# Graph attention with layer norm on 8 cores: the wa row product signalled by itself, the adjacency issue behind it, s1's product moved, a turn between the halves

## The chip, the cores and the metric
One Trainium2 chip, all 8 cores, each with 512 of the 4096 item rows; nothing passes between cores. The metric is device time in microseconds of the slowest core. A core has TensorE (PE, matmul), VectorE (DVE), ScalarE (ACT), GpSimd (POOL) and SyncE (SP); each runs its own list of instructions in order, and they wait for each other on semaphores. DMA transfers are asked for from SP, ACT and POOL.

## The reference
```python
Wh = x @ W;  We = ent @ W
scores = (Wh @ a1)[:, None] + (We @ a2)[None, :]
e = where(scores > 0, scores, 0.2 * scores)
e = where(adj > 0, e, -9e15)
h = softmax(e, axis=1) @ ent + x
out = layernorm(x + elu(h))        # x: 4096 x 64, ent: 4096 x 64, adj: 4096 x 4096 int32, about 2 ones a row
```

## The kernel before
The 4096 entities lie in 32 tiles of 128 (partitions); a core's 512 items lie along the free dimension. Scores need only two vectors: `s1` of the items and `s2` of the entities, since W a1 and W a2 are found first from `wa` (W transposed beside a1 and a2). The 32 tiles form five groups of 4, 4, 8, 8, 8 (`GROUPS`); the adjacency comes in seven loads of 4, 4, 4, 4, 8, 4, 4 tiles (`LOADS`), cast from int32 to bf16 on the way.

**Loads.** ACT asks for entity piece 0 (8 tiles), SP for `wa`, the entity pieces 1 to 3 (10, 10, 4 tiles) and `xt` (items transposed). POOL waits for entity piece 0 (L269), asks for adjacency load 0, waits for entity piece 1 (L272) and asks for the other six (L273). SP asks for `xr` once load 0 has landed.

**Head.** TensorE warms up with matmuls whose result nobody reads (`warm(n)`, L589, 512 columns bf16). Then two products of `wa`: L600 puts the row W a2 on all partitions (into bank `aux`), L601 the column W a1 (also into `aux`), and the second signals for both. VectorE takes the column (L292), then for each entity piece multiplies (L296) and sums (L301) into `s2`; ScalarE sums piece 1. L422 takes the largest absolute value, TensorE spreads it (L608), and a chain of small vector instructions makes from it a scale of 128 levels. L611 and L612 are the products of the wa column with `xt`, into the banks `top` and `s1p`. For each entity tile, VectorE or ScalarE lays a thermometer of levels (`thermo`, L304, L492).

**Group by group.** VectorE turns an adjacency load into walls (L309: a huge number where there is no edge). TensorE counts, per item and level, how many walls stand (`count_all` L625 for the totals, `count_levels` L636). ScalarE finds the levels reached (L498), TensorE turns them into a bound of the row's maximum (`level_row`, L648 to L654), ScalarE copies it (`low_row`, L505), VectorE finishes it (`m_row`, L321). So the softmax runs without a second pass.

**Tile by tile.** m_wall = m_row + wall (VectorE L329 for even tiles, POOL L278 for odd ones), z (VectorE L340), prob = exp (ScalarE L541), sums over entities (TensorE L681, for the last group L693 in two halves of the items, the halves of the last tiles separately). A finished group's sums are copied by ScalarE (L515), turned by TensorE (L717), and added by VectorE (L357) after ScalarE has rescaled the older ones (L525). At the end ScalarE copies each half of the last group (L563), TensorE turns it (L705), and VectorE and ScalarE add, divide, apply elu and the norm.

The order is written by hand: tuples of slots say at which tile a step stands in an engine's list. `COPY_SLOT` is ScalarE's copy of a group's sums (behind that tile's prob), `TURN_SLOT` TensorE's turn, `WALL_SLOT` the walls of a load on VectorE: load 2 at tile 0, load 3 at tile 2. `HALF_TILES = 5` says that the last five tiles' first halves are summed ahead of their second halves.

Of the kernel before, what the change touches and what calls it, by code (L numbers as in the profile page):

```python
# [5 lines left out]
ALU = mybir.AluOpType  # L6
# [6 lines left out]
P = 128  # L13
ALPHA = 0.2
# [19 lines left out]
REACHED_SLOT = (-1, -1, 3, 10, 16)  # L34
LOW_SLOT = (-1, 0, 4, 11, 18)
RESCALE_SLOT = (-1, 2, 9, 17, 24)
COPY_SLOT = (6, 14, 20, 27)
TURN_SLOT = (8, 15, 22, 27)
SCALE_SLOT = (-1, 11, 19, 26)
TAKE_SLOT = (-1, 18, 24)  # L40
BARE_SLOT = 22
# [3 lines left out]
ENT_TILES = 4  # L45
ENT_EARLY = 4
HALF_TILES = 5
WARM = (5, 3, 2, 3, 3)


def gat_layernorm(nc, adj_t, x_t, x_rows, ent_rows, w_a, out):
    F = x_t.shape[0]
# [4 lines left out]
    G = len(GROUPS)  # L57
# [28 lines left out]
    with ExitStack() as ctx:  # L86
# [6 lines left out]
        def sem(name):  # L93
            return ctx.enter_context(nc.semaphore(name))

        s1p = ps("s1p", [P, N_I])
        numer = [ps(f"numer{n}", [P, N_I]) for n in range(2)]
        absent = ps("absent", [P, N_I])
        lev = ps("lev", [P, N_I])
        turned = ps("turned", [P, N_I])  # L100
        aux = ps("aux", [P, N_I])
# [19 lines left out]
        xt = sb("xt", [F, N_I], F32)  # L121
        wa = sb("wa", [F, F + 2], F32)
        wa_col = sb("wa_col", [F, 1], F32)
# [42 lines left out]
        ent_loaded = [sem(f"ent_loaded{n}") for n in range(NP)]  # L166
# [8 lines left out]
        steps_made = sem("steps_made")  # L175
        consts_made = sem("consts_made")
        x_less_made = sem("x_less_made")
        wa_mm = sem("wa_mm")
        wa_col_made = sem("wa_col_made")
        s1p_mm = sem("s1p_mm")  # L180
# [80 lines left out]
        @block.gpsimd  # L261
        def _(pool):
            nc.gpsimd.memset(ident[:, :], 0.0).then_inc(ident_zero, 1)
            pool.wait_ge(ident_zero, 1)
            nc.gpsimd.affine_select(out=ident[:, :], in_=ident[:, :], compare_op=ALU.not_equal, fill=1.0, base=0,
                                    pattern=[[-1, P]], channel_multiplier=1).then_inc(ident_made, 1)
            nc.gpsimd.iota(steps_row[:, :], [[1, LEVELS]], base=0, channel_multiplier=0,
                           allow_small_or_imprecise_dtypes=True).then_inc(steps_made, 1)
            pool.wait_ge(ent_loaded[0], 16)  # L269
            for v in range(NL):  # L270
                if v == 1:
                    pool.wait_ge(ent_loaded[1], 16)  # L272
                pool.dma_start(tile_of(adj, LOAD_AT[v], LOADS[v]), tile_of(adj_t, LOAD_AT[v], LOADS[v])).then_inc(adj_loaded[v], 16)  # L273

            for t in BY_POOL:
                pool.wait_ge(m_wall_by_dve, BY_DVE.index(t - 1) + 1)
                pool.wait_ge(walls_made, LOAD_OF[t] + 1)
                nc.gpsimd.tensor_tensor(m_wall[:, t % YR, :], m_row[:, GROUP_OF[t] % 2, :], tile_of(wall, t),  # L278
                                        ALU.add).then_inc(m_wall_by_pool, 1)

        @block.vector
        def _(dve):
# [5 lines left out]
            dve.wait_ge(ident_made, 1)  # L288
            nc.vector.tensor_copy(ident_bf[:, :], ident[:, :]).then_inc(ident_bf_made, 1)

            dve.wait_ge(wa_mm, 1)
            nc.vector.tensor_scalar(wa_col[:, :], aux[0:F, 0:1], 1.0 - ALPHA, None, ALU.mult).then_inc(wa_col_made, 1)  # L292

            def multiply(n):
                dve.wait_ge(ent_loaded[n], 16)
                nc.vector.tensor_tensor(ent_wa[:, PIECE[n], :], ent[:, PIECE[n], 0:F],  # L296
                                        aux[:, F:2 * F].unsqueeze(1).to_broadcast([P, PIECES[n], F]), ALU.mult).then_inc(ent_wa_made, 1)

            def add_up(n):
                dve.wait_ge(ent_wa_made, n + 1)  # L300
                nc.vector.tensor_reduce(s2[:, PIECE[n]], ent_wa[:, PIECE[n], :], AX_X, ALU.add).then_inc(s2_made, 1)  # L301
# [114 lines left out]
            for n in range(NP):  # L416
                multiply(n)
                if n != SUMMED_BY_ACT:
                    add_up(n)
            dve.wait_ge(s2_made, NP - 1)  # L420
            dve.wait_ge(s2_by_act, PIECES[SUMMED_BY_ACT])
            nc.vector.tensor_reduce(end[:, :], s2[:, :], AX_X, ALU.max, apply_absolute_value=True).then_inc(end_made, 1)  # L422
# [64 lines left out]
        def _(act):  # L487
# [51 lines left out]
            for t in range(TILES):  # L539
# [5 lines left out]
                for g in range(1, G):  # L545
# [6 lines left out]
                    if g < G - 1 and t == SCALE_SLOT[g]:  # L552
                        scale_sums(g)
                if t in COPY_SLOT:
                    copy_sums(COPY_SLOT.index(t))
                for n, at in enumerate(LEVELS_SLOT):
# [29 lines left out]
        def _(pe):  # L586
            def warm(n):
                for _ in range(n):
                    nc.tensor.matmul(numer[1][:, :], ones_bf[:, :], ones_bf[:, :].unsqueeze(1).to_broadcast([P, N_I // P, P]),  # L589
                                     start=True, stop=True)  # L590
# [6 lines left out]
            pe.wait_ge(consts_made, 4)  # L597
            warm(WARM[0])
            pe.wait_ge(w_loaded, 16)
            nc.tensor.matmul(aux[:, F:2 * F], wa[:, F + 1:F + 2].to_broadcast([F, P]), wa[:, 0:F], start=True, stop=True)  # L600
            nc.tensor.matmul(aux[0:F, 0:2], wa[:, 0:F], wa[:, F:F + 2], start=True, stop=True).then_inc(wa_mm, 1)  # L601
            warm(WARM[1])
            for n in range(ENT_EARLY):
                add_entities(n)
            warm(WARM[4])
            pe.wait_ge(end_made, 1)
            pe.wait_ge(ident_bf_made, 1)
            nc.tensor.matmul(lev[:, 0:P], end[:, 0:1].to_broadcast([P, P]), ident_bf[:, :], start=True, stop=True).then_inc(end_spread, 1)  # L608
            pe.wait_ge(wa_col_made, 1)
            pe.wait_ge(xt_loaded, 16)  # L610
            nc.tensor.matmul(top[:, :], wa_col[:, 0:1].to_broadcast([F, P]), xt[:, :], start=True, stop=False, skip_group_check=True)  # L611
            nc.tensor.matmul(s1p[:, :], wa_col[:, 0:1].to_broadcast([F, P]), xt[:, :], start=True, stop=True).then_inc(s1p_mm, 1)  # L612

            def wait_levels(n):
                if n in LEVELS_BY_DVE:
# [70 lines left out]
            def half_sums(t, n):  # L686
                if t == LATE:
                    pe.wait_ge(sums_copied, G - 2)
                    pe.wait_ge(reached_made, G)
                pe.wait_ge(prob_made, t + 1)  # L690
                bank = (numer[(G - 1) % 2], absent)[n]
                part = slice(n * CUT, (n + 1) * CUT)
                mm = nc.tensor.matmul(bank[0:FE, part], ent[:, t, :], prob[:, t, part], start=t == LATE, stop=t == TILES - 1)  # L693
                if t == TILES - 1:
                    mm.then_inc(sums_made, 1)
# [12 lines left out]
            def turn_sums(g):  # L708
                pe.wait_ge(sums_copied, g + 1)
                if g == 0:  # L710
                    pe.wait_ge(ent_sum_made, 1)
                elif g == 1:
                    pe.wait_ge(scaled_made, 1)
                else:
                    pe.wait_ge(acc_made, g - 1)
                for c in range(CH):
                    mm = nc.tensor.transpose(turned[:, c * FE:(c + 1) * FE], numer_sb[:, c * P:(c + 1) * P], ident[0:FE, 0:FE])  # L717
                mm.then_inc(sums_turned, 1)

            count_all(0)  # L720
            warm(WARM[2])
            count_levels(0)
            warm(WARM[3])
            level_row(0)
            count_all(1)
            count_levels(1)
# [5 lines left out]
            for t in range(TILES - HALF_TILES + LAG):  # L732
# [15 lines left out]
                if t >= LATE + LAG:  # L748
                    half_sums(t - LAG, 0)
                    half_sums(t - LAG, 1)  # L750
                if t in TURN_SLOT:
                    turn_sums(TURN_SLOT.index(t))
            for t in range(TILES - HALF_TILES, TILES):
                half_sums(t, 0)
            for t in range(TILES - HALF_TILES, TILES):
                half_sums(t, 1)
                if t == TILES - 4:
                    turn_last(0, turned)
# [34 lines left out]
```

## Time and profile before
| | us |
|---|---|
| median of 2 runs | 71.96 (71.14 and 72.78) |
| the profiled execution | 71.08 |
| its longest span, core 2 | 69.3 |
| spans of all cores | 68.0 to 69.3 |
| busy on core 2: PE, DVE, ACT, POOL | 56.3, 53.1, 43.8, 22.1 |

```profile
PE   2969942997899858998999999999999989992000
DVE  3008488896989499999994499999949999568850
ACT  3400490496277529999999376959996999505220
PEclk9999999999999999999999999999999999999955
DMA  0898999999999999999700000000000000000011
```
The span is cut into 40 equal slices of 1.73 us; a digit is the busy share of one, in tenths. PEclk is the clock granted to TensorE in tenths of full speed, DMA the mean share of the 16 DMA engines. A span runs from a core's first instruction to its last; the device time has something around it. In rows of a timeline, the first number is the start in us from the span's start, the second the time taken, x the number of instructions merged, and the bracket the idle time of that engine before them with what ended it. PEld is TensorE's load of weights.

### The profile page before, as it was taken

How to read it: one execution, taken by the hardware profiler on the slowest of the kernel's cores; microseconds unless marked ns; L12 is line 12 of the kernel's file. 1: busy time of each engine (PE TensorE's matmuls, PEld its weight loads, DVE VectorE, ACT ScalarE, POOL GpSimd, SP SyncE). 2: the span in 40 equal slices, each digit the busy share in tenths (PEclk: the TensorE clock that was granted, in tenths of full speed). 3: DMA queues.
4: the chain of work that ended last, by engine and by line, in shares of the span. 5: the costliest groups of instructions: out<-in, count | busy, mean ns of one | idle time of the engine just before them, and what ended most of it. 6: DMA issues, size and time to landing. Idle time of an engine off the chain costs nothing.

```text
span 69.3 us, 963 instructions; the slowest of 8 cores (68.0 to 69.3 us)
## 1 busy us (share of the span) xinstructions
PE 56.3 (81%) x255; PEld 24.5 (35%) x255; DVE 53.1 (77%) x136; ACT 43.8 (63%) x112; POOL 22.1 (32%) x29
## 2 busy tenths in 40 slices
PE   2969942997899858998999999999999989992000
PEld 1155712232564132332444343343233544551000
DVE  3008488896989499999994499999949999568850
ACT  3400490496277529999999376959996999505220
POOL 5040890000006025560660156667244771000000
PEclk9999999999999999999999999999999999999955
DMA  0898999999999999999700000000000000000011
GB/s 0 190 209 121 214 172 149 161 156 168 165 190 187 151 170 168 135 175 168 149 19 0 0 0 0 0 0 0 0 0 9 0 0 0 0 0 0 5 38 38
DMA packets 2181, 5.73 MB, mean 83 GB/s; under 512 B 320, under 2 KB 832, under 8 KB 2048
## 3 DMA queue, kind: packets, MB, share of 16 engines
q0 software_dynamic: 1008, 4.19, 37.8%
q1 hardware_dynamic: 1024, 1.21, 8.5%
q10 hardware_dynamic: 144, 0.27, 1.4%
q8 instruction: 2, 0.03, 0.2%
q14 instruction: 3, 0.02, 0.1%
HBM read 9.73 MB, written 0.13 MB: 142 GB/s over the span
## 4 chain that ended last, share of the span: by engine, by line
PE 34%; DMA 30%; DVE 14%; ACT 10%; issue 6%; POOL 2%; SPq 1%; DVEq 0%; ACTq 0%
DMA adj<-adj_t 22%; PE numer L681 19%; DMA ent<-ent_rows 8%; PE absent L636 5%; ACT prob L541 5%; PE numer L693 4%; DVE z L340 3%; PE turned L717 2%; DVE wall L309 2%; POOL adj L273 2%; ACT thermo L492 1%; ACT scaled L525 1%; PE absent L693 1%; DVE m_wall L329 1%; DVE stats L401 1%
## 5 line engine op out<-in xcount | busy, mean ns | idle before, releaser
L278 POOL TENSOR_TENSOR m_wall<-m_row,wall 128x512 bf16<-128x512 bf16 x15 | 17.3, 1155 | 29.7 <-DVE m_wall L329 29.7
L541 ACT ACTIVATE prob<-z,s_bias 128x512 f32<-128x512 f32 x32 | 22.2, 717 | 3.4 <-DVE z L340 3.2
L681 PE MATMUL numer<-prob,ent 128*65 128x512 f32 x48 | 23.3, 597 | 0.0
L340 DVE SCALAR_TENSOR_TENSOR z<-s1p,s_kink,m_wall 128x512 f32<-128x512 f32 x32 | 22.5, 743 | 0.1
L492 ACT ACTIVATE thermo<-steps_row,s_next 128x128 bf16<-128x128 bf16 x20 | 7.0, 394 | 2.8 <-DVE s_next L434 2.8
L636 PE MATMUL absent<-wall,thermo 128*128 128x512 bf16 x32 | 8.1, 380 | 0.8 <-DVE wall L309 0.8
L681 PEld LDWEIGHTS numer<-prob,ent 128*65 128x65 f32 x48 | 5.8, 137 | 7.4 <-ACT prob L541 3.4
L329 DVE TENSOR_TENSOR m_wall<-m_row,wall 128x512 bf16<-128x512 bf16 (+1 forms) x16 | 7.0, 435 | 0.2
L589 PE MATMUL numer<-ones_bf 128*128 128x512 bf16 x16 | 6.0, 503 | 1.2 <-DVE eps L287 1.2
L309 DVE TENSOR_SCALAR wall<-adj 128x2048 bf16<-128x2048 bf16 (+1 forms) x7 | 5.3, 764 | 1.9 <-DMA adj<-adj_t 1.9
L530 ACT ACTIVATE ent_wa<-ent_wa 128x64 f32<-128x64 f32 x10 | 2.4, 242 | 5.4 <-DVE ent_wa L296 5.4
L273 POOL DMA_DIRECT2D adj<-adj_t x7 | 3.9, 574 | 4.9 <-DMA ent<-ent_rows 4.9
L636 PEld LDWEIGHTS absent<-wall,thermo 128*128 128x128 bf16 x32 | 2.7, 97 | 5.6 <-DVE wall L309 2.2
L693 PE MATMUL numer<-prob,ent 128*65 128x256 f32 x16 | 4.6, 389 | 0.0
L594 PE MATMUL turned<-ent,ones 128*128 128x256 f32 x16 | 4.6, 425 | 0.0
L498 ACT ACTIVATE reached<-absent,reach_col 128x512 bf16<-128x512 f32 x5 | 3.4, 678 | 1.4 <-PE absent L636 1.3
L693 PE MATMUL absent<-prob,ent 128*65 128x256 f32 x16 | 4.2, 379 | 0.0
L594 PEld LDWEIGHTS turned<-ent,ones 128*128 128x128 f32 x16 | 3.6, 227 | 1.1 <-issue 0.3
L296 DVE TENSOR_TENSOR ent_wa<-ent,aux 128x640 f32<-128x640 f32 (+2 forms) x4 | 2.7, 680 | 1.5 <-DMA ent<-ent_rows 1.5
L321 DVE SCALAR_TENSOR_TENSOR m_row<-low_row,low_width,top 128x512 bf16<-128x512 f32 x5 | 3.7, 741 | 0.1
L505 ACT COPY low_row<-lev 128x512 f32<-128x512 f32 x5 | 2.9, 578 | 1.1 <-PE lev L648 0.9
L292 DVE TENSOR_SCALAR wa_col<-aux 64x1 f32<-64x1 f32 x1 | 0.1, 149 | 3.4 <-PE aux L601 3.4
(90 smaller groups left out, 59.0 us busy)
## 6 DMA issues: line engine op xcount, KB each, us to landing
adj<-adj_t POOLq DMA_DIRECT2D x6, 512.0 KB, 13.8
adj<-adj_t POOLq DMA_DIRECT2D x1, 1024.0 KB, 21.4
ent<-ent_rows SPq DMA_DIRECT2D x2, 325.0 KB, 6.2
ent<-ent_rows ACTq DMA_DIRECT2D x1, 260.0 KB, 3.2
ent<-ent_rows SPq DMA_DIRECT2D x1, 130.0 KB, 6.8
xt<-x_t SPq DMA_DIRECT2D x1, 128.0 KB, 6.8
xr<-x_rows SPq DMA_DIRECT2D x1, 128.0 KB, 8.6
out<-y_out SPq DMA_DIRECT2D x2, 64.0 KB, 1.6
```

What stands on the lines that cost most here:

```text
L273: pool.dma_start(tile_of(adj, LOAD_AT[v], LOADS[v]), tile_of(adj_t, LOAD_AT[v], LOADS[v])).then_inc(adj_loaded[v], 16)
L278: nc.gpsimd.tensor_tensor(m_wall[:, t % YR, :], m_row[:, GROUP_OF[t] % 2, :], tile_of(wall, t), ALU.add).then_inc(m_wall_by_pool, 1)
L309: nc.vector.tensor_scalar(tile_of(wall, LOAD_AT[v], LOADS[v]), tile_of(adj, LOAD_AT[v], LOADS[v]), 0.0, WALL, ALU.is_le, ALU.mult).then_in ...
L329: nc.vector.tensor_tensor(m_wall[:, t % YR:t % YR + n, :], m_row[:, g % 2, :].unsqueeze(1).to_broadcast([P, n, N_I]), tile_of(wall, t, n). ...
L340: nc.vector.scalar_tensor_tensor(out=z[:, t % ZR, :], in0=s1p[:, :], scalar=s2_kink[:, t:t + 1], in1=m_wall[:, t % YR, :], op0=ALU.max, op ...
L492: nc.scalar.activation(thermo[:, t, :], steps_row[:, :], ACT.Relu, bias=s2_next[:, t:t + 1], scale=-1.0).then_inc(thermo_by_act, 1)
L541: nc.scalar.activation(prob[:, t, :], z[:, t % ZR, :], ACT.Exp, bias=s2_bias[:, t:t + 1]).then_inc(prob_made, 1)
L589: nc.tensor.matmul(numer[1][:, :], ones_bf[:, :], ones_bf[:, :].unsqueeze(1).to_broadcast([P, N_I // P, P]), start=True, stop=True)
L594: nc.tensor.matmul(turned[:, 0:PER * F], ones[:, :], ent[:, n * PER:(n + 1) * PER, 0:F], start=n == 0, stop=n == NE - 1, skip_group_check= ...
L636: mm = nc.tensor.matmul(absent[:, :], thermo[:, n, :], tile_of(wall, n), start=n == 0, stop=n == START[g + 1] - 1, skip_group_check=True)
L681: mm = nc.tensor.matmul(numer[g % 2][0:FE, :], ent[:, t, :], prob[:, t, :], start=t == START[g], stop=t == START[g + 1] - 1)
L693: mm = nc.tensor.matmul(bank[0:FE, part], ent[:, t, :], prob[:, t, part], start=t == LATE, stop=t == TILES - 1)
```

## The change
The wa row product signals by itself (`wa_row_mm`); both VectorE's multiplies and POOL's first adjacency issue wait for that. The wa column product goes to bank `lev`, and VectorE takes the column behind the first multiply and sum. s1p's product moves from behind top's to between `count_levels(0)` and `level_row(0)`. The numbers of warm matmuls change: (first, behind the wa products, ahead of the end matmul, behind top's product, between the two counts) are now 5, 1, 4, 2, 2; they were 5, 3, 3, none, 2, with 3 more where s1p's product is now. The copy of group 3's sums goes from behind prob 27 to behind prob 28 on ScalarE, and its turn from ahead of the last five tiles' half sums to behind the second of them.

```diff
-COPY_SLOT = (6, 14, 20, 27)
-TURN_SLOT = (8, 15, 22, 27)
+COPY_SLOT = (6, 14, 20, 28)
+TURN_SLOT = (8, 15, 22)
...
-WARM = (5, 3, 2, 3, 3)
+WARM = (5, 1, 4, 2, 2)
...
-            pool.wait_ge(ent_loaded[0], 16)
+            pool.wait_ge(wa_row_mm, 1)
             for v in range(NL):
                 if v == 1:
                     pool.wait_ge(ent_loaded[1], 16)
...
-            dve.wait_ge(wa_mm, 1)
-            nc.vector.tensor_scalar(wa_col[:, :], aux[0:F, 0:1], 1.0 - ALPHA, None, ALU.mult).then_inc(wa_col_made, 1)
+            def find_wa_col():
+                dve.wait_ge(wa_mm, 1)
+                nc.vector.tensor_scalar(wa_col[:, :], lev[0:F, 0:1], 1.0 - ALPHA, None, ALU.mult).then_inc(wa_col_made, 1)

             def multiply(n):
+                dve.wait_ge(wa_row_mm, 1)
                 dve.wait_ge(ent_loaded[n], 16)
...
                 multiply(n)
                 if n != SUMMED_BY_ACT:
                     add_up(n)
+                if n == 0:
+                    find_wa_col()
...
-            nc.tensor.matmul(aux[:, F:2 * F], wa[:, F + 1:F + 2].to_broadcast([F, P]), wa[:, 0:F], start=True, stop=True)
-            nc.tensor.matmul(aux[0:F, 0:2], wa[:, 0:F], wa[:, F:F + 2], start=True, stop=True).then_inc(wa_mm, 1)
+            nc.tensor.matmul(aux[:, F:2 * F], wa[:, F + 1:F + 2].to_broadcast([F, P]), wa[:, 0:F], start=True, stop=True).then_inc(wa_row_mm, 1)
+            nc.tensor.matmul(lev[0:F, 0:2], wa[:, 0:F], wa[:, F:F + 2], start=True, stop=True).then_inc(wa_mm, 1)
             warm(WARM[1])
             for n in range(ENT_EARLY):
                 add_entities(n)
-            warm(WARM[4])
+            warm(WARM[2])
...
             nc.tensor.matmul(top[:, :], wa_col[:, 0:1].to_broadcast([F, P]), xt[:, :], start=True, stop=False, skip_group_check=True)
-            nc.tensor.matmul(s1p[:, :], wa_col[:, 0:1].to_broadcast([F, P]), xt[:, :], start=True, stop=True).then_inc(s1p_mm, 1)
+            warm(WARM[3])
...
             count_all(0)
-            warm(WARM[2])
+            warm(WARM[4])
             count_levels(0)
-            warm(WARM[3])
+            nc.tensor.matmul(s1p[:, :], wa_col[:, 0:1].to_broadcast([F, P]), xt[:, :], start=True, stop=True).then_inc(s1p_mm, 1)
             level_row(0)
...
             for t in range(TILES - HALF_TILES, TILES):
                 half_sums(t, 0)
+                if t == COPY_SLOT[G - 2]:
+                    turn_sums(G - 2)
```

## Rows read from the trace of the kernel before
**Rows 1.** The table of cores: span and mean granted clock.
```profile
core 1: 68.6 us, clock 0.948
core 2: 69.3 us, clock 0.973
...
core 5: 68.0 us, clock 0.986
...
core 7: 69.2 us, clock 0.984
```
**Rows 2.** The chain that ended last, core 2: start us, us, what.
```profile
8.26 15.23 DMA adj<-adj_t
...
32.56 1.90 PE absent L636 x8
```
**Rows 3.** Timelines of VectorE, walls of load 3, on cores 1, 2, 5, 7.
```profile
22.82 0.69 DVE L309 TENSOR_SCALAR wall<-adj 128x2048 bf16<-128x2048 bf16 x1
...
23.51 0.69 DVE L309 TENSOR_SCALAR wall<-adj 128x2048 bf16<-128x2048 bf16 x1 [1.03 <-DMA adj<-adj_t]
...
22.25 0.69 DVE L309 TENSOR_SCALAR wall<-adj 128x2048 bf16<-128x2048 bf16 x1 [0.84 <-DMA adj<-adj_t]
...
23.43 0.69 DVE L309 TENSOR_SCALAR wall<-adj 128x2048 bf16<-128x2048 bf16 x1 [1.15 <-DMA adj<-adj_t]
```
**Rows 4.** Timeline of POOL's adjacency issues: two rows of core 2, one of core 7.
```profile
4.21 0.70 POOL L273 DMA_DIRECT2D adj<-adj_t  x1 [2.54 <-DMA ent<-ent_rows]
...
7.22 3.17 POOL L273 DMA_DIRECT2D adj<-adj_t  x6 [2.31 <-DMA ent<-ent_rows]
...
5.85 3.17 POOL L273 DMA_DIRECT2D adj<-adj_t  x6 [0.54 <-DMA ent<-ent_rows]
```
**Rows 5.** Timeline of core 2, the wa row product and VectorE's multiplies.
```profile
4.13 0.69 PE L600 MATMUL aux<-wa 64*128 64x64 f32 x2 [0.60 <-DMA wa<-w_a]
...
5.23 0.67 DVE L296 TENSOR_TENSOR ent_wa<-ent,aux 128x512 f32<-128x512 f32 x1
...
6.94 0.82 DVE L296 TENSOR_TENSOR ent_wa<-ent,aux 128x640 f32<-128x640 f32 x1 [0.33 <-DMA ent<-ent_rows]
...
8.92 0.82 DVE L296 TENSOR_TENSOR ent_wa<-ent,aux 128x640 f32<-128x640 f32 x1 [1.16 <-DMA ent<-ent_rows]
```
**Rows 6.** Windows of core 2: busy times by engine, clock, DMA share, GB/s.
```profile
2.00:4.00 2.00, 1.53 (x4) 0.30 (x2) 0.00 (x0) 0.43 (x1) 0.00 (x0) 1.00 0.87 247
4.00:6.00 2.00, 1.87 (x7) 1.18 (x8) 0.81 (x3) 0.00 (x0) 0.70 (x1) 1.00 1.00 128
6.00:8.00 2.00, 2.00 (x7) 1.61 (x6) 1.44 (x2) 0.20 (x2) 0.78 (x2) 1.00 0.81 165
```
**Rows 7.** Timeline of core 2 around s1p's old and new place.
```profile
11.66 0.23 PE L608 MATMUL lev<-ident_bf,end 128*128 128x128 bf16 x1 [2.18 <-DVE end L422]
...
12.78 1.02 PE L612 MATMUL s1p<-xt,wa_col 64*128 64x512 f32 x2
...
13.80 0.69 DVE L309 TENSOR_SCALAR wall<-adj 128x2048 bf16<-128x2048 bf16 x1
...
15.41 0.81 PE L589 MATMUL numer<-ones_bf 128*128 128x512 bf16 x3
...
16.42 0.39 PE L648 MATMUL lev<-reached,slope_width 128*128 128x512 bf16 x1 [0.19 <-ACT reached L498]
...
17.57 0.75 DVE L321 SCALAR_TENSOR_TENSOR m_row<-low_row,low_width,top 128x512 bf16<-128x512 f32 x1
```
**Rows 8.** Page of core 1, clock granted in its 40 slices.
```profile
PEclk9999999955999999999999999999999999999955
```
**Rows 9.** Timeline of core 2, copy and turn of group 3's sums.
```profile
56.42 0.56 ACT L515 COPY numer_sb<-numer 65x512 f32<-65x512 f32 x1
...
56.88 2.56 ACT L541 ACTIVATE prob<-z,s_bias 128x512 f32<-128x512 f32 x4
...
57.03 0.46 PE L717 MATMUL turned<-ident,numer_sb 65*128 65x65 f32 x4 [0.24 <-ACT numer_sb L515]
```

More of the change, by code:

```diff
@@ L177, in gat_layernorm @@
         x_less_made = sem("x_less_made")
+        wa_row_mm = sem("wa_row_mm")
         wa_mm = sem("wa_mm")
```

## The prediction
> **What bounds the kernel now.** I read the table of cores first. The slowest core, core 2, spans 69.3 us and its clock is near full, so this execution is free of a slowed die; the spans run from 68.0 to 69.3 us [rows 1]. The execution itself took 71.08 us, 1.78 us more than the longest span, and that 1.78 is kept.
>
> Next the chain that ended last, in order of time. It stands on the adjacency transfer from 8.26 us for 15.23 us, so until 23.49, and from 32.56 it is TensorE's, starting with eight count matmuls [rows 2]. What lies between is one busy VectorE.
>
> What links transfer and span is seen core by core. The vector instruction that turns the fourth adjacency load (v = 3) into walls (call its start W3) is at 23.51 on core 2, and VectorE stood idle for 1.03 us before it, for the DMA. On cores 1, 5 and 7 it is at 22.82, 22.25 and 23.43, behind waits of between nothing and 1.15 us [rows 3]. Subtract from the spans: 69.3 - 23.51 = 45.79, 68.6 - 22.82 = 45.78, 68.0 - 22.25 = 45.75, 69.2 - 23.43 = 45.77 [rows 1, 3]. So the end is W3 + 45.8 us, whatever came before. An edit ahead of W3 is worth what it does to the landing of load 3; an edit behind it is worth what it takes from the 45.8.
>
> **POOL's first adjacency issue.** It now waits for the first wa matmul instead of for entity piece 0. On core 2 it went at 4.21 [rows 4]. The matmul begins at 4.13 and takes 0.69, to 4.82 [rows 5]; with a few hundredths to wake POOL the issue comes at about 4.85, so 0.64 later. It pulls all seven adjacency loads, since POOL's queue is in order, but the other six wait for entity piece 1 anyway and went at 7.22 [rows 4].
> Does the later issue move load 3? Two bounds. The high one: the stream simply slides, +0.64. The low one: the DMA engines had entity rows to move all the while (VectorE still waits for entity piece 2 until 8.92 [rows 5]), so the total through the engines is conserved, and the entity pieces come earlier by what the adjacency gives way. Their share shows the price of this: 0.87 while only entities moved (2 to 4 us), 1.00 with both (4 to 6 us) [rows 6]. Filling 0.64 us at 0.87 instead of 1.00 loses 0.13 x 0.64 = 0.08 us of transfer. There can be a gain too: in 6 to 8 us the share is 0.81, and the six loads are not issued before 7.22. If entity piece 1 lands earlier they go out earlier; on core 7 POOL was free of its first issue only at 5.31, and the six went at 5.85, after 0.54 us of waiting [rows 4]. A filled hole is 0.19 x 2 = 0.38 us. But core 7 was no better for it at W3 (23.43 against 23.51) [rows 3], so I take no gain. Value taken: **+0.08**, with ends -0.38 and +0.64.
>
> **VectorE's head.** The wa column (L292) goes behind the first multiply and sum, and the first multiply waits for the first matmul (4.82) instead of the second. It started at 5.23 and will start near 4.9, 0.33 earlier. The next multiply started at 6.94 after 0.33 us of waiting for entity piece 1 [rows 5]: the gain goes into that wait, and the 0.15 us column fits there too. TensorE needs the column only behind the end matmul at 11.66 [rows 7]. If pieces 1 and 2 land up to 0.6 earlier, levels are made earlier by as much, and this ends in the DMA waits ahead of W3. Worth 0. Moving the column product to the bank of lev lets VectorE read the row product while it is written; the end matmul overwrites lev only after the column was read, in program order.
>
> **s1p's product.** It was two passes of 512 columns from 12.78, 1.02 us in all [rows 7]. Two warm matmuls take its place. The counts of group 0 behind it feed a reduction that VectorE reaches only after the wall of load 0 (13.80 + 0.69 = 14.49), so an earlier count is worth nothing [rows 7]. Its new place is where three warm matmuls stood at 15.41 for 0.81 us, to 16.22, while TensorE waited for ScalarE; lev's product began at 16.42 after 0.19 us idle [rows 7]. s1p takes 1.02 - 0.81 = 0.21 more, to 16.43: lev's product is late by 0.01, at worst by a tenth. Its cover is VectorE, busy with load 1's wall and its reduction until m_row at 17.57 [rows 7]; if it is gone, the tenth falls into the 1.03 us wait ahead of W3 [rows 3]. s1p itself is first read behind 17.57, over 1 us after it ends. Worth 0.
>
> **Warm matmuls and the clock.** Ahead of the end matmul there are now 1 + 4 instead of 3 + 3, behind it 2 more. In core 2's record the granted clock is 1.00 in every window up to 8 us [rows 6], and the end matmul came after 2.18 us idle [rows 7]. The gap after the change should be 2.2 to 2.7 us, as entity piece 1 sets when the early sums are done. What would a lower level cost in the head? Core 1 had it: its clock row shows 0.5, which is 1.2 of 2.4 GHz, in two slices of 1.7 us (13.7 to 17.2 us) [rows 8]. There VectorE came to W3 without waiting for the DMA, so the head had used up the whole wait of some 1.0 us that the others have; yet W3 was 22.82, earlier than core 2's, and the span W3 + 45.78 [rows 1, 3]. On the slowest core such a fall would take the 1.03 us and little more. So 0, with +0.1 as the far end.
> The Trainium skill ("TensorE: Matmul & The Clock Gate", HAM oscillation) says that idle gaps drop TensorE to its lower level and that the work behind then starts cold; that speaks against fewer early warm matmuls. By that rule the matmuls between 11.7 and 17 us would double, and core 1 shows that about one microsecond of delay at W3 is what comes of it.
>
> **The tail.** The copy of group 3's sums moves from behind prob 27 to behind prob 28, and its turn from ahead of the half sums to between the second and the third tile of half 0. ScalarE ran copy (56.42) and probs 28 to 31 (56.88 to 59.44) without a gap [rows 9]. The four start about 0.61 apart. New order: prob 28 at 56.42, copy at 57.03, prob 29 at 57.49, where it was anyway; prob 31 ends at 59.44 as before, and the copies and norms behind it stand still. TensorE turned at 57.03, right behind the copy; now half sums 27 and 28 come first (to about 57.6), the copy ends at 57.03 + 0.56 = 57.6, the turn takes 0.46 and ends before 58.1, when prob 29 is ready (57.49 + 0.61). It fits in TensorE's wait for ScalarE. VectorE adds the turned sums at 58.2, behind z of tile 31. Worth 0; ends: -0.24, if what counts is TensorE's idle time ahead of that turn [rows 9], and +0.3, if the turn starts 0.6 late and holds half the remaining sums.
>
> **Sum.** 69.3 + 1.78 = 71.08; +0.08 + 0 + 0 + 0 + 0 = 71.16, say 71.2 us. This is against the profiled execution; the two timed runs are 71.14 and 72.78, and their median 71.96 lies between two kinds of execution. The faster one agrees with the profile, and I forecast that one.
>
> **Rivals.**
> The delay goes through. For it: entities alone fill only 0.87 of the engines [rows 6], and read core by core most cores that issued early have an early W3. Against: both can follow from when a core's first bytes arrive, and core 7, the last to issue, is no later at W3 than core 2 [rows 3, 4]. Time: 71.08 + 0.64 = 71.7.
> The adjacency comes earlier, by the filled hole. For it: the 0.81 share. Against: core 7. Time: 71.08 - 0.38 = 70.7. Even if the whole 1.03 us wait ahead of W3 went, it would be 70.05, within 2%.
> The tail gains: TensorE's 0.24 before the turn is on the chain. Against: the half sums wait for prob each time. Time: 70.8 to 70.9.
> Slower: the new pattern of warm matmuls and s1p makes the clock fall not in the head, but past 32.56, where TensorE is the chain [rows 2]. For it: core 1 fell once, for about 3.4 us. Against: no core has it there. At the lower level TensorE does half: 3.4 / 2 = 1.7 us, 72.8. It decides from the point where the fall reaches 2.9 us of that stretch (1.45 us, 2%).
> The edit does nothing at all: first issue unmoved. Against: 4.82 is later than 4.21 on the rows. Time 71.1, not to be told from my forecast.
>
> **How the numbers follow.** Chances: forecast with the case of no effect 0.54, delay goes through 0.18, adjacency earlier 0.14, tail gains 0.06, clock 0.06, several gains together beyond 2% 0.02. A measurement of this kernel can tell about 2% from no change. The small gains lie above 70.5, the delay with the spread of executions below 72.3: range 70.5 to 72.4, which leaves out the clock case and part of the small ones. The forecast's own range is 70.9 to 71.5. Faster by over 2% (below 69.7): 0.04, the two hundredths of several gains and two for a faster draw of the slowest core. Slower by over 2% (above 72.5): 0.08, the clock and the far end of the delay. Within: 0.88.
>
> **What would show it.** Right: first adjacency issue 0.6 later, directly behind the matmul; the six others earlier (below 6.5 us); the first multiply near 4.9; W3 within 0.3 of 23.5 on the slowest core and span minus W3 still 45.8; lev's first product within 0.1 of where ScalarE releases it; prob 31 and the first last copy unmoved against W3. Wrong: W3 at 24 or later (the delay), or span minus W3 off by more than 0.3 (the tail), or a clock below 1.00 behind 32 us.

## The result, and the profile after

The changed kernel takes 72.57 us (median of 11 runs) beside 72.65 us (10 runs) of the kernel before on the same chip. Single runs of both scatter, up to 73.92 and 73.3 us, because in some executions the cores of a die run at a lower clock; between undisturbed runs, from which every ratio and mean span here is taken, the ratio is **1.0192 [1.013, 1.0254]** (in brackets the 95% interval). So the change costs about 2%, 1.4 us of 72. The profiled execution took 71.91 us, against 71.08 before: +0.83.

The spans and the fourth walls, W3 (now L312), on cores 2, 4 and 7, from the table of cores and the timelines of VectorE; they answer to [rows 1, 3]:

```profile
core 2: 69.7 us, clock 0.990
...
core 4: 70.1 us, clock 0.972
...
core 7: 68.0 us, clock 0.986
```
```profile
23.88 0.69 DVE L312 TENSOR_SCALAR wall<-adj 128x2048 bf16<-128x2048 bf16 x1 [0.80 <-DMA adj<-adj_t]
...
24.34 0.70 DVE L312 TENSOR_SCALAR wall<-adj 128x2048 bf16<-128x2048 bf16 x1 [1.73 <-DMA adj<-adj_t]
...
22.25 0.69 DVE L312 TENSOR_SCALAR wall<-adj 128x2048 bf16<-128x2048 bf16 x1 [1.01 <-DMA adj<-adj_t]
```

69.7 - 23.88, 70.1 - 24.34 and 68.0 - 22.25 are 45.82, 45.76 and 45.75: what lies behind W3 is as long as it was. The loss is ahead of W3. Averaged over the eight cores W3 went from 22.99 to 23.50; on the slowest core from 23.51 (core 2) to 24.34 (core 4), +0.83, the whole of it. VectorE waited 1.73 us for the DMA there. On cores 1, 3 and 6 it came to W3 (22.61, 23.50, 23.57) without any wait: there VectorE's own work set W3 and not the adjacency, so the average of +0.51 isn't the stream's alone.

Core 2's head, from the timeline, answers to [rows 4, 5]:

```profile
4.64 0.69 PE L605 MATMUL aux<-wa 64*128 64x64 f32 x2 [1.11 <-DMA wa<-w_a]
...
5.37 0.69 DVE L299 TENSOR_TENSOR ent_wa<-ent,aux 128x512 f32<-128x512 f32 x1 [3.62 <-PE aux L605]
...
5.64 3.89 POOL L274 DMA_DIRECT2D adj<-adj_t  x7 [3.98 <-PE aux L605]
...
8.38 0.82 DVE L299 TENSOR_TENSOR ent_wa<-ent,aux 128x640 f32<-128x640 f32 x1 [0.81 <-DMA ent<-ent_rows]
```

VectorE starts 0.73 us after the matmul does (1.10 before), POOL issues 1.00 us after (0.08 before). Here all seven issues go in one batch, for piece 1 had landed meanwhile. Across the cores the first issue moved from 4.04 to 5.05 on average; counted from the start of the matmul it went from 0.05 to 0.08 us to 0.99 to 1.00 us on every core, so +0.93, and the rest is when `wa` landed.

The view that shows what this does is one that the prediction didn't read: the DMA queues by window. q1 is SP's queue (entities, x_t), q0 is POOL's (adjacency); the columns are packets, MB, and the time that the packets took as a share of 16 engines. The kernel before, core 2 (issue at 4.21): windows 4 to 6, 7 to 8, 8 to 9 and 9 to 10 us.

```profile
q1 hardware_dynamic: 115, 0.26, 100.3%
...
q1 hardware_dynamic: 128, 0.17, 70.7%
q0 software_dynamic: 2, 0.01, 5.1%
...
q0 software_dynamic: 28, 0.11, 63.7%
q1 hardware_dynamic: 94, 0.12, 41.3%
...
q0 software_dynamic: 40, 0.16, 110.4%
q1 hardware_dynamic: 3, 0.00, 0.6%
```

The changed kernel, core 2 (issue at 5.64), the same four windows:

```profile
q1 hardware_dynamic: 149, 0.34, 86.3%
...
q1 hardware_dynamic: 171, 0.21, 65.9%
q0 software_dynamic: 2, 0.01, 19.5%
...
q0 software_dynamic: 16, 0.07, 119.6%
q1 hardware_dynamic: 16, 0.02, 4.4%
...
q0 software_dynamic: 20, 0.08, 58.3%
```

Two things are to be seen. First, from 4 to 6 us the kernel before moves entities alone, though the adjacency was issued at 4.21: its first two packets stand in the window from 7 to 8 us. They stand there in the changed kernel too: on this core the first packet starts at 7.54 us before and at 7.58 after, though the issue is 1.43 us later (over the eight cores 6.69 and 7.03 on average, +0.34 for +1.01). So the stream did not begin later by what its issue was late; it came up to speed more slowly. Second, before, q0 is getting going while q1 still has 94 packets to move. After the change q1 is nearly drained at 8 us, and q0 isn't up to speed: from 8 to 10 us both queues together carry 0.07 + 0.02 + 0.08 = 0.17 MB, where it was 0.11 + 0.12 + 0.16 = 0.39 MB, and no entity row is left in either kernel behind 10 us. The engines were not idle in 8 to 9 us, but each packet was long: share x 16 us / packets is 1.2 us for those 16, against 0.44 us for the 40 of the kernel before. By 11 us core 2 has 72 adjacency packets instead of 111; 39 packets at 40 to 44 per us are about 0.9 us. That isn't what W3 pays: on core 2 it went from 23.51 to 23.88, +0.37.

The same count (adjacency packets by 11 us) on the other cores: before, the four that issue last (0, 2, 4, 7) have 111 to 122 and the four others 141 to 149. After, the cores whose issue comes at 5.02 or later have 72 to 102 (0, 2, 4, 6; core 3, at 5.10, is an exception), the others 134 to 149. Core 5 (issue 4.58) lost its time later: 26 packets from 11 to 12 us, where the others have 41 to 53. Its W3, 24.03, is the second latest, so a slow start explains most late cores but not this one.

### The profile page after: what moved, and what is told of

It is laid out like the page before. It is cut to its first block, busy times and chain, and to the rows that moved or that the text cites. A ratio compares the mean times of both kernels' runs of the same rounds, so it can differ in the third digit from the quotient of the medians.

```text
span 70.1 us, 963 instructions; the slowest of 8 cores (68.0 to 70.1 us)
## 1 busy us (share of the span) xinstructions
PE 56.8 (81%) x253; PEld 24.6 (35%) x253; DVE 53.1 (76%) x136; ACT 43.8 (63%) x112; POOL 22.1 (32%) x29
## 4 chain that ended last, share of the span: by engine, by line
PE 32%; DMA 31%; DVE 13%; ACT 11%; issue 7%; POOL 1%; SPq 1%; DVEq 0%; ACTq 0%
DMA adj<-adj_t 23%; PE numer L686 19%; DMA ent<-ent_rows 8%; ACT prob L546 6%; PE absent L641 5%; DVE z L343 3%; PE numer L698 3%; DVE wall L312 2%; ACT scaled L530 1%; POOL adj L274 1%; ACT thermo L497 1%; PE absent L698 1%; DVE m_wall L332 1%; PE turned L722 1%; DVE stats L404 1%
## 5 line engine op out<-in xcount | busy, mean ns | idle before, releaser
L312 DVE TENSOR_SCALAR wall<-adj 128x2048 bf16<-128x2048 bf16 (+1 forms) x7 | 5.3, 764 | 3.1 <-DMA adj<-adj_t 3.1
L594 PE MATMUL numer<-ones_bf 128*128 128x512 bf16 x14 | 5.1, 485 | 1.2 <-DVE eps L288 1.2
L599 PE MATMUL turned<-ent,ones 128*128 128x256 f32 x16 | 5.2, 472 | 0.0
L675 PE MATMUL lev<-ones_bf,m_row 1*128 1x1 bf16 x16 | 1.3, 162 | 2.0 <-DVE m_row L324 2.0
```

The source lines that it names most:

```text
L312: nc.vector.tensor_scalar(tile_of(wall, LOAD_AT[v], LOADS[v]), tile_of(adj, LOAD_AT[v], LOADS[v]), 0.0, WALL, ALU.is_le, ALU.mult).then_in ...
L599: nc.tensor.matmul(turned[:, 0:PER * F], ones[:, :], ent[:, n * PER:(n + 1) * PER, 0:F], start=n == 0, stop=n == NE - 1, skip_group_check= ...
```

## Experiments

All are timed against the kernel before on the same chip. "First issue" is the mean over the eight cores of the profiled execution.

**The changed kernel with POOL's old wait.** The first two kernels split the change: is it POOL's wait or the rest (warm matmuls, s1p, the head, the tail)?

```diff
-            pool.wait_ge(wa_row_mm, 1)
+            pool.wait_ge(ent_loaded[0], 16)
```

> The changed kernel with one line undone: POOL's first adjacency issue waits for entity piece 0 again. Theory (the late issue slides the whole adjacency stream, and nothing else in the change costs anything): first issue back at wa's matmul start + 0.07 us, the eight W3 (start of the walls of load 3) fall back by about 0.5 us on the mean, time 0.99 to 1.00 of the kernel before. Rival 1 (the warm matmuls, s1p's place and VectorE's head cost it): stays slower, ratio 1.015 to 1.02, with span minus W3 or the wait ahead of W3 changed. Rival 2 (W3 differs only by the draw of the cores): ratio between, spans of both kernels spread alike.

0.9996 [0.9951, 1.0042]; first issue 4.02; mean span 68.20, where the kernel before has 68.21. All of the loss goes with this line. Its core 2, issue at 4.38, windows 8 to 9 and 9 to 10 of the queues, looks like the kernel before:

```profile
q0 software_dynamic: 30, 0.12, 73.2%
q1 hardware_dynamic: 31, 0.04, 11.7%
...
q0 software_dynamic: 43, 0.18, 106.2%
q1 hardware_dynamic: 4, 0.00, 1.2%
```

**The kernel before with the new wait alone.**

```diff
-            pool.wait_ge(ent_loaded[0], 16)
+            pool.wait_ge(wa_row_mm, 1)
...
-... wa[:, 0:F], start=True, stop=True)
+... wa[:, 0:F], start=True, stop=True).then_inc(wa_row_mm, 1)
```

> The kernel before with one part of the change alone: the row product of wa signals, and POOL's first adjacency issue waits for it. Theory (late issue): the whole loss is here, ratio 1.013 to 1.025, first issue 0.9 us later than wa's matmul start + 0.07 us, span minus W3 still 45.8 us. Rival 1 (the other parts cost it): 1.00. Rival 2: within 0.5% of the kernel before, W3 of the slowest core within 0.3 us.

1.0147 [1.0108, 1.0185]; first issue 5.03, mean span 68.73 (+0.52), slowest core +0.96. The interval overlaps that of the whole change: POOL's wait alone brings most or all of it. Core 4 of this kernel, its issue (all seven loads) and the queues from 8 to 9 and 9 to 10 us:

```profile
5.43 3.89 POOL L274 DMA_DIRECT2D adj<-adj_t  x7 [3.76 <-PE aux L601]
```
```profile
q0 software_dynamic: 11, 0.05, 91.3%
q1 hardware_dynamic: 2, 0.00, 0.1%
...
q0 software_dynamic: 24, 0.10, 59.8%
```

0.15 MB in two microseconds, the pattern of the changed kernel, without its warm matmuls, its s1p or its tail.

**More and less delay.** All seven loads behind piece 1; and no wait at all ahead of the first.

```diff
-            pool.wait_ge(ent_loaded[0], 16)
+            pool.wait_ge(ent_loaded[1], 16)
             for v in range(NL):
-                if v == 1:
-                    pool.wait_ge(ent_loaded[1], 16)
```

> The kernel before with the dose raised: all seven adjacency loads behind entity piece 1, so the first issue near 5 us or later instead of near 4 us, the six others 0.7 us behind it. Theory of a sliding stream: W3 rises by what the issue is late, less than 1 us net if the entity pieces land earlier for it; ratio 1.015 to 1.03. Theory of my forecast (the bytes are conserved, the share of the DMA engines is what is lost, 0.13 of the delay): +0.1 to +0.2 us, ratio 1.00.

1.0433 [1.0367, 1.0498]; first issue 6.50. Core 1, which issues last, is the slowest:

```profile
8.21 3.89 POOL L271 DMA_DIRECT2D adj<-adj_t  x7 [6.55 <-DMA ent<-ent_rows]
...
26.45 0.69 DVE L307 TENSOR_SCALAR wall<-adj 128x2048 bf16<-128x2048 bf16 x1 [1.35 <-DMA adj<-adj_t]
```

Core 5, the first to issue (5.47), has W3 at 21.99, and core 0 (5.79) at 21.70. So within this run the cores that issue late are the worse off, and one that issues ahead of the others can be better off than in the kernel before.

```diff
-            pool.wait_ge(ent_loaded[0], 16)
```

> The kernel before with the dose taken away: no wait ahead of the first adjacency issue, which then goes near 1.7 us, 2 to 2.5 us earlier. Theory of a sliding stream: W3 up to 1 us earlier until VectorE no longer waits there (the wait ahead of W3 is about 1.0 us), but wa and entity pieces 0 and 1 land later by what the adjacency takes, and the head may become the bound; ratio 0.985 to 1.00 if the stream wins, 1.00 to 1.02 if the head is late. Theory of conserved bytes: W3 unmoved, entity pieces later, ratio 1.00 to 1.01.

1.1051 [1.0979, 1.1124]; first issue 1.73. Too early is worse: the adjacency's packets now start at 4.2 to 4.7 us, among the entity rows, and hold these back (on core 3 the last goes at 11.78 us, in the kernel before at 9.13). Core 4's walls of load 3 stand at 30.95, with no wait for the DMA ahead of them:

```profile
30.95 0.68 DVE L308 TENSOR_SCALAR wall<-adj 128x2048 bf16<-128x2048 bf16 x1
```

VectorE's head is what is late there. A part of this can be TensorE's clock: on seven of the cores it fell to its lower level (1.2 GHz) between about 12 and 26 us, on core 4 for 10.2 us. It isn't the whole, as core 3 had no such fall and W3 at 26.98. The first issue is a trade between two streams, and both ends of it cost.

**Is it the batch of seven?** Where the first issue is late, it and the six others often go together, so the batch could be the cause rather than the time. The kernel before, with its second wait removed, issues seven at 4.11:

```diff
-                if v == 1:
-                    pool.wait_ge(ent_loaded[1], 16)
```

> The kernel before without the wait for entity piece 1: all seven adjacency loads are issued back to back from near 4.1 us, as early as the first one ever was. Theory of the batch (when POOL issues seven loads in a row, the first one's data does not start until 2 to 3 us later, where a load issued alone starts at once, and what covers that start is the entity rows still to come): the adjacency flow starts near 6.5 us, entity pieces 1 to 3 land earlier, a weak spot in the DMA share near 7 to 9 us; ratio 1.00 to 1.01. Theory of the late first issue (only the time of the first issue counts): nothing lost, ratio 0.99 to 1.00.

0.9986 [0.9942, 1.0029]: a batch of seven that starts in time costs nothing. The other way round, the new wait with the six held back behind the second product sums:

```diff
-            pool.wait_ge(ent_loaded[0], 16)
+            pool.wait_ge(wa_row_mm, 1)
             for v in range(NL):
                 if v == 1:
                     pool.wait_ge(ent_loaded[1], 16)
+                    pool.wait_ge(s2_made, 1)
```

> The kernel before with POOL's first issue behind the wa row product, as in the change, and the six others behind VectorE's first sum too, so that at least 1.5 us lie between first issue and the six. Theory of the batch: the hole in the DMA share on the cores that issued seven in a row is gone, ratio falls from 1.015 to 1.00 to 1.006. Theory of the late first issue: the first is as late as before, ratio stays 1.01 to 1.02.

1.0111 [1.0073, 1.0149], first issue 4.96: holding the six apart leaves the loss. And the first load alone behind piece 1, six behind piece 2:

```diff
-            pool.wait_ge(ent_loaded[0], 16)
+            pool.wait_ge(ent_loaded[1], 16)
             for v in range(NL):
                 if v == 1:
-                    pool.wait_ge(ent_loaded[1], 16)
+                    pool.wait_ge(ent_loaded[2], 16)
```

> The kernel before with the first adjacency issue behind entity piece 1 and the six others behind entity piece 2. With all seven behind piece 1 the time was 4.3% more, and core 1 moved nothing between 9.5 and 10.5 us though the first issue was at 8.21. Theory of the batch: a first load issued alone starts within 1 us, the hole shrinks to that, ratio 1.01 to 1.03. Theory of the late first issue: the hole is as long as with seven, ratio 1.04 or more.

1.0296 [1.0223, 1.0368]; first issue 6.49. Core 4 issues a single load when little else is under way. Its row, and the queues from 8 to 9, 9 to 10 and 10 to 11 us:

```profile
7.40 0.70 POOL L273 DMA_DIRECT2D adj<-adj_t  x1 [5.73 <-DMA ent<-ent_rows]
```
```profile
q1 hardware_dynamic: 4, 0.01, 1.6%
...
q0 software_dynamic: 7, 0.03, 42.1%
...
q0 software_dynamic: 19, 0.08, 75.0%
```

From issue at 7.40 to the first packet at 9.84 there are 2.4 us in which SP's queue moves 28 last packets, none behind 8.3 us, then come slow packets (0.42 x 16 / 7 = 0.96 us each). So a start-up of this length is there without a crowd ahead of it. It isn't a constant: core 1 of the same kernel, which issues at 6.00 among entity rows, has its first packet after 1.4 us. The batch is no cure, and not the main cause; that this kernel costs less than the one with seven behind piece 1 (1.030 against 1.043, at the same first issue) doesn't show a share of the batch either: the intervals touch, and its latest core issues at 7.40 where that of the other issues at 8.21.

**The tail alone.**

```diff
-COPY_SLOT = (6, 14, 20, 27)
-TURN_SLOT = (8, 15, 22, 27)
+COPY_SLOT = (6, 14, 20, 28)
+TURN_SLOT = (8, 15, 22)
...
                 half_sums(t, 0)
+                if t == COPY_SLOT[G - 2]:
+                    turn_sums(G - 2)
```

> The kernel before with the tail's part of the change alone: the copy of group 3's sums behind prob 28, its turn between the second and third tile of half 0. My forecast: nothing, ratio 0.998 to 1.002, span minus W3 45.8 us as before, prob 31 ends at the same distance from W3. Rival: TensorE's idle time ahead of the turn was on the chain, ratio 0.996, span minus W3 45.5 us.

1.0044 [0.9998, 1.0091], which doesn't tell no effect from a small loss. The profile is sharper: on six cores span minus W3 is 45.8 again. On cores 3 and 4 it is 46.75 and 46.70, and core 4's windows from 24 to 30 us show why (the number ahead of the last two is the granted clock):

```profile
24.00:26.00 2.00, 1.32 (x12) 0.70 (x13) 1.97 (x4) 0.69 (x3) 0.84 (x1) 0.82 1.07 184
26.00:28.00 2.00, 2.00 (x4) 0.48 (x3) 2.00 (x6) 1.85 (x4) 1.16 (x2) 0.50 0.95 145
28.00:30.00 2.00, 2.00 (x7) 0.82 (x6) 1.00 (x2) 1.52 (x4) 0.31 (x1) 0.82 1.05 188
```

The clock fell to its lower level (0.50, 1.2 GHz) about 2 us behind W3 (23.20), TensorE is busy throughout 26 to 30 us, and VectorE falls to 1.00 of 2.00 waiting. The price is 0.9 us. The tail's edit isn't needed for it: core 6 of the kernel with seven loads behind piece 1 and core 7 of the one with the first behind piece 1 have such a fall from 25.8 and 26.7 us, and both have span minus W3 at 46.61. It is the kind of fall that the prediction's clock rival described, some 7 us earlier and at half its 1.7 us; in the changed kernel the granted clock is 1.00 on all cores from 24 to 64 us.

**Fixed times of the first issue.** These put small memsets of unread memory ahead of POOL's first issue, to look for a better time than 4.0 us. First 15 of them, with the wait for piece 0 kept behind them:

```diff
+            for k in range(15):
+                nc.gpsimd.memset(idle[:, k * P:(k + 1) * P], 0.0)
             pool.wait_ge(ent_loaded[0], 16)
```

> The kernel before with 15 memsets of a tile that nobody reads ahead of POOL's wait for entity piece 0, so that the first adjacency issue comes at one and the same time on all cores (an estimate from the 0.20 us memset: 5 to 5.9 us), whenever their wa landed. Theory A (a late issue costs by its own lateness against the moment the entity rows run out; what spreads the cores is that late starters issue late): the mean of the cores' spans rises by 0.5 us or more, but the slowest core by no more than the mean, since no core is later than another. Theory B (a core that issues later than the other cores loses bandwidth to them, on top): the same for the spread, and the early cores' gain is gone. Theory C (the spread has nothing to do with the issue): slowest minus mean stays as with the row product, 1.0 us, against 0.6 us before.

It missed its dose: a memset took 0.15 us, the issue stayed at 4.12, and the ratio is 1.0023 [0.9989, 1.0057]. Seven of them without the wait for piece 0:

> The kernel before with the first adjacency issue at one time on all cores and ahead of entity piece 0: 7 memsets of a tile that nobody reads, then the issue without a wait (about 3.3 to 3.8 us by the 0.20 us memset). It is the other side of the dose: without any wait (1.73 us) the kernel was 10.5% slower, since the entity rows came late. If the optimum is flat from 3.5 to 4.5 us: ratio 0.995 to 1.005. If issuing at one time evens the cores: slowest minus mean below 0.6 us, ratio 0.99 to 1.00. If the adjacency ahead of the entities costs by its amount: 1.01 to 1.04, VectorE then comes to W3 without a DMA wait.

Here the dose held: issue at 2.64 to 2.72 on every core, and 1.0541 [1.0485, 1.0597]. The table of cores, its slowest and its quickest:

```profile
core 0: 72.4 us, clock 0.920
...
core 4: 68.2 us, clock 0.988
```

SP's queue moves the last entity row at 11.01 us on core 4 and at 11.29 to 13.43 on the others. Core 4 is also the only one whose clock stayed up in the head, and its W3 is at 22.41, as with an issue near 4 us; the seven others fell to the lower level for 3.4 to 6.8 us between about 13 and 20 us and have W3 at 23.06 to 26.67. The latest two, cores 0 and 6, are those with 6.8 us. Late entities and the clock's fall go together here, and no run separates them.

A chain of seven or eight larger memsets, each behind the one before, and then the wait for piece 0:

```diff
+            for k in range(7):
+                if k > 0:
+                    pool.wait_ge(idled, k)
+                nc.gpsimd.memset(idle[:, :], 0.0).then_inc(idled, 1)
+            pool.wait_ge(idled, 7)
             pool.wait_ge(ent_loaded[0], 16)
```

> The kernel before; POOL waits, ahead of its first adjacency issue, for seven memsets one behind the other as well as for entity piece 0, so that the first issue comes at one time on all cores: 4.85 to 5.1 us by the 0.45 us between POOL's first two instructions. That is the mean of the issues with the row product (5.03 us, from 4.59 to 5.47), without their spread. Theory A (the loss sits on the cores that issue beyond about 5.2 us, where the entity rows run out first): little is lost, ratio 1.000 to 1.006, slowest minus mean 0.6 us as before. Theory B (every 0.1 us of mean delay costs all cores alike, the stream slides): mean span +0.5 us, ratio 1.007 to 1.01.

> The same with eight memsets: first issue at 5.3 to 5.6 us on all cores, where the slowest cores of the changed kernel issue (5.24 to 5.64). Theory A (the moment when the entity rows run out is passed): mean span +0.8 to +1.3 us on all cores, ratio 1.012 to 1.02, slowest minus mean no more than 0.7 us. Theory C (a late issue costs a core only what the others take meanwhile, so with all late alike nobody loses): ratio 1.000 to 1.008.

The issue was not fixed, it ran from 3.96 to 4.87 (mean 4.54) and from 4.11 to 4.70 (mean 4.43). The ratios are 1.0104 [1.0038, 1.017] and 1.0066 [1.0016, 1.0116]. As two more points on the curve they serve:

| Mean first issue, us | Kernel | Ratio to before |
|---|---|---|
| 1.73 | no wait | 1.105 |
| 2.70 | seven memsets, no wait for piece 0 | 1.054 |
| 4.02 | changed, POOL's old wait | 1.000 |
| 4.11 | seven behind piece 0 | 0.999 |
| 4.12 | fifteen memsets | 1.002 |
| 4.43 | chain of eight | 1.007 |
| 4.54 | chain of seven | 1.010 |
| 4.96 | new wait, six held back | 1.011 |
| 5.03 | new wait alone | 1.015 |
| 5.05 | the change | 1.019 |
| 6.49 | first behind piece 1, six behind piece 2 | 1.030 |
| 6.50 | seven behind piece 1 | 1.043 |

The valley is near 4 us, where the kernel before stands (4.04), and no kernel tried is faster than it beyond its interval. Between 2.70 and 4.02 none was tried.

## Why the prediction was wrong

The median of 72.57 us lies above the stated 70.5 to 72.4 us; the profiled execution, 71.91, moved by +0.83 where +0.08 was forecast. The sign of the delay that the prediction named, W3 at 24 or later, came: 24.34.

**Span = W3 + 45.8: right.** It held on every core of the changed kernel (45.73 to 45.82) and, with five exceptions, on all cores of the fourteen kernels (45.7 to 45.9). Four of the five are the cores whose clock fell behind W3 (46.6 to 46.75). The fifth is core 6 of the kernel before (46.27), which the prediction's four cores left out: VectorE waited there for the adjacency once more, 0.42 us at the next wall. It is what let every experiment be read at one instruction.

**First issue +0.64: mis-sized, the edit made it +0.93 on every core, and +1.0 with the draw of `wa`.** The prediction gave POOL a few hundredths to wake behind the matmul. VectorE needed 0.04 us after its end (5.37 against 4.64 + 0.69), POOL 0.31 (5.64).

**That the engines "had entity rows to move all the while", and that "their share shows the price of this", 0.87 for entities alone and 1.00 with both [rows 6], so +0.08: this is the step that failed.** The 1.00 of the window from 4 to 6 us was entities alone; the queue rows show no adjacency packet there. The row showed busy engines, not whose packets kept them busy. The prediction took the total through the engines as conserved, so that entities gain what the adjacency gives up. That can hold only while both queues have packets ready. POOL's load has none for 1.4 to 3.9 us after its issue (all cores of all kernels) and on the late cores is slow for another 1 to 2 us; in the kernel before, entity rows fill that time on core 2 (94 packets from 8 to 9 us), and behind the later issue they have run out (16). What the trade gave the entities was worth nothing, and W3 came 0.51 us later on the average core and 0.83 on the slowest. The bound that the prediction kept, +0.64 for a stream that simply slides, was a bound only at a slide of 0.64; with the real slide it is +1.0, and the result lies between.

The Trainium skill ("DMA: Bandwidth & Descriptors", Specifications) puts the first byte of a load that GpSimd issues at about 1 us after it. This case's traces don't agree: 2.4 us on core 4 of the kernel that issues one load when little else moves, 1.4 us at the least on any core, and the measurement decides. By the page's figure, an estimate, the issue at 5.64 on core 2 would have its first packet at 6.6; it came at 7.58.

**"Core 7 was no better for it at W3": misused.** Core 7 spoke against a gain from an earlier batch of six, but it also issued its first load last and was among the slow cores: that fits the rival as well, and was used against it.

**The rival "the delay goes through", 71.7 us, was the right one in kind**, and had 0.18. With the 1.0 us of the real delay it gives 72.1; the profiled execution took 71.91. It was kept low by an argument from conservation that a view of each queue would have refuted.

**VectorE's head: right.** 0.37 earlier against the matmul (forecast 0.33), and worth nothing that shows, as the changed kernel with POOL's old wait is level with the kernel before.

**s1p: right in worth.** Core 2 from the timeline, answers to [rows 7]:

```profile
15.08 1.12 PE L728 MATMUL s1p<-xt,wa_col 64*128 64x512 f32 x2
...
15.25 0.69 ACT L503 ACTIVATE reached<-absent,reach_col 128x512 bf16<-128x512 f32 x1 [0.21 <-PE absent L641]
...
16.13 0.39 PE L653 MATMUL lev<-reached,slope_width 128*128 128x512 bf16 x1
...
17.07 0.69 DVE L312 TENSOR_SCALAR wall<-adj 128x2048 bf16<-128x2048 bf16 x1 [1.19 <-DMA adj<-adj_t]
```

lev's product starts 0.19 us behind reached's end, 0.05 before: late by 0.14, a little over the 0.01 to 0.1 of the forecast. The 1.19 us for which VectorE then waits for the adjacency covers it.

**Warm matmuls and the clock: right for the slowest core.** Cores 1, 3 and 6 of the changed kernel fell to the lower level for 3.4 us each in the head (mean clocks 0.944 to 0.964), where the kernel before has one such core. They are the three that came to W3 without waiting for the adjacency, and none is the slowest; core 6 has W3 at 23.57, with 22.03 before. Their span minus W3 is 45.8 like the rest. That the new warm matmuls cause such falls isn't shown: with POOL's old wait no core of the profiled execution has one. **Tail: right.** From W3 to the first of the last copies it is 61.01 - 24.34 = 36.67 us on core 4, and 60.18 - 23.51 = 36.67 on core 2 before:

```profile
61.01 0.37 ACT L568 COPY numer_sb<-numer 65x256 f32<-65x256 f32 x1 [0.74 <-PE numer L698]
```

**The six others below 6.5 us: in part.** They went so on cores 0, 1 and 2, in one batch with the first, and on core 7 (6.17); on the others at 7.26 to 7.96. It made no difference that the runs show.

**What stays open.** The fixed-time kernels and the batch kernels show that the time of the first issue decides on the late side, and the queue rows fit an uncovered start-up as its mechanism; no kernel was run that gives the start-up more entity traffic as cover at the late issue, so the cover itself is argued from the traces. Why the slowest core loses more than the mean (+0.96 against +0.52 with the new wait alone), and whether cores that start ahead take bandwidth from those behind, is open too. With the new wait alone, the adjacency packets from 8 to 9 us take 0.48 to 1.33 us each on the four cores that issue last (0, 2, 4, 7) and 0.33 to 0.38 on the others, which fits such contention and a slow start alike. For the early side it is open how the cost divides between late entities and the clock's fall.

## What to carry to other kernels

Before costing a moved transfer, read the DMA queues one by one in short windows around its issue: when its first packet moves, how long it takes to full rate, and what other traffic covers that time. A full share of the DMA engines doesn't say whose packets fill it. A semaphore moved "by half a microsecond" needs the wake time of the engine that waits for it, and a load that heads a long stream should be tested at several issue times, since too early and too late both cost. Look at the granted clock of each core before giving the cost of an issue time to the DMA.

## What the runs showed of the hardware

- A load issued by POOL (int32 to bf16) moved its first packet 2.3 to 2.8 us after its issue on the eight cores that issued it at 6.2 us or later, when the entity rows were nearly out; with entity rows under way the trail was 1.4 to 3.9 us. On core 2 of the changed kernel the packets from 8 to 9 us took 1.2 us each, the steady ones of the kernel before 0.44 us; at full rate the queue moved some 40 packets, 0.16 MB, per us.
- POOL's wake behind a matmul's semaphore took 0.31 us after its end, VectorE's 0.04 us.
- Issued 1.3 us earlier (2.70 against 4.04), the same stream cost 5.4%, with the clock at its lower level for 3.4 to 6.8 us on seven cores; 1 us later, it cost 1 to 2%.
- A memset of 128x128 bf16 on POOL took 0.15 us; fifteen of them didn't delay the issue beyond the wait that stood there.
- A fall of the granted clock for 3.4 us that began at 24.9 to 26.7 us, behind W3, cost 0.8 to 0.9 us on the four cores that had it; falls ahead of W3 left span minus W3 at 45.8.
